# Gate products of 42 channels on the crosswise quarters of TensorE, next to the output products

**Profile.** How to read it: one execution, slowest core, us unless ns; L and a number is a source line. 1 busy time by engine, 2 the same in 40 slices (tenths; PEclk the granted TensorE clock), 3 DMA queues, 4 the chain that set the end, 5 groups by cost and what they waited for, 6 DMA issues and landing times. The chain is left out here.

```text
span 9187.9 us, 202861 instructions
## 1 busy us (share of the span) xinstructions
PE 8467.4 (92%) x82258; PEld 5525.6 (60%) x82258; DVE 8000.4 (87%) x11203; ACT 5173.3 (56%) x8027; POOL 1604.8 (17%) x1834
## 2 busy tenths in 40 slices
PE   0899989999899998998989999899998999899998
PEld 0566655656566664665656666565565666556565
DVE  7799988888799998879869999887887999898886
ACT  0455555576655556556765554656675555555666
POOL 0000003333300001232320000223341000023333
PEclk9899999999999998999999999999999999999999
DMA  4789876585688887557569887846667878765855
GB/s 113 173 189 197 188 195 205 175 259 152 169 188 192 188 196 224 165 179 240 168 166 196 190 191 167 256 157 213 197 178 158 179 171 179 178 208 182 258 150 156
DMA packets 1370028, 1719.03 MB, mean 187 GB/s; under 512 B 849788, under 2 KB 1081356, under 8 KB 1283852
## 3 DMA queue, kind: packets, MB, share of 16 engines
q1 hardware_dynamic: 1369100, 1706.04, 72.3%
HBM read 852.77 MB, written 514.86 MB: 149 GB/s over the span
## 5 line engine op out<-in xcount | busy, mean ns | idle before, releaser
L1181 DVE SCALAR_TENSOR_TENSOR F<-U,LW,F 106x512 f32<-106x512 f32 x2048 | 1537.2, 751 | 63.5
L1776 PE MATMUL ps<-fp,Dwr 128*128 128x512 f32 x6144 | 1548.8, 401 | 1.6 <-DVE tt L1544 1.6
L1776 PEld LDWEIGHTS ps<-fp,Dwr 128*128 128x128 f32 x6144 | 1115.2, 188 | 617.6 <-ACT x L1865 289.6
L1048 ACT ACTIVATE xr<-P 64x1024 fp32r<-64x1024 f32 x512 | 542.9, 1060 | 780.7 <-issue 770.6
L1865 ACT ACTIVATE x<-ps,cst 128x512 f32<-128x512 f32 x512 | 351.8, 687 | 1038.7 <-PE ps L1789 1034.2
L871 PE MATMUL ps<-P,WP 128*128 128x512 f32 x3072 | 859.9, 416 | 52.6 <-DMA H<-P 50.9
L1789 PE MATMUL ps<-XP,Cwr 128*128 128x512 f32 x3072 | 805.5, 399 | 82.2 <-DVE XP L1911 82.2
L871 PE MATMUL ps<-H,WP 128*128 128x512 f32 x3072 | 819.9, 402 | 0.0
L871 PEld LDWEIGHTS ps<-P,WP 128*128 128x128 f32 x3072 | 567.0, 191 | 391.5 <-issue 206.9
L1922 DVE SCALAR_TENSOR_TENSOR x<-fx,g,x 128x512 f32<-128x512 f32 x512 | 382.9, 748 | 467.3 <-ACT x L1865 467.0
L1424 PE MATMUL ps<-fp,Bwr 128*128 128x512 f32 x3072 | 774.9, 403 | 0.4 <-DVE tt L1544 0.3
(11 more groups left out here) (302 smaller groups left out, 16726.8 us busy)
## 6 DMA issues: line engine op xcount, KB each, us to landing
H<-P SPq DMA_DIRECT2D x512, 585.0 KB, 7.4
raw<-x SPq DMA_DIRECT2D x240, 640.0 KB, 9.5
fx_d<-fx SPq DMA_DIRECT2D x112, 1024.0 KB, 6.6
fl_d<-fp SPq DMA_DIRECT2D x112, 1024.0 KB, 6.9
fp<-fl_d SPq DMA_DIRECT2D x112, 1024.0 KB, 6.7
fx<-fx_d SPq DMA_DIRECT2D x112, 1024.0 KB, 5.4
XT<-xT SPq DMA_DIRECT2D x256, 256.0 KB, 7.5
x1h_d<-xo SPq DMA_DIRECT2D x256, 256.0 KB, 9.2
```

What stands on the lines that cost most here:

```text
L1048: ins = e.activation(xr[t % 2][hf], src, ACT.Copy)
L1181: ins = e.scalar_tensor_tensor(o, u, wd[0:106, i:i + 1], o, ALU.mult, ALU.add)
L1776: ins = e.matmul(bank(m)[:], Dwr[:, w, c:c + 128], fq[n % 2][x][:, s2, :], start=(s2 == 0 and w == 0 and x == 0), stop=False)
```

**Old kernel.**

- profiled execution, time: 9189.68 us
- its span: 9187.9 us
- busy, whole span: PE, DVE, ACT, POOL: 92%, 87%, 56%, 17%
- batch 0, layer 0, 330 to 1230 us: PE busy, DVE busy, ACT busy: 899.22, 879.24, 477.54 us
- the same stretch, matmul records of L898: 236 (4 a step: 59 steps)
- the same stretch, DVE's waits for PE: 1.5 us
- batch 3, layer 0, 7100 to 7950 us: PE busy, DVE busy, ACT busy: 848.66, 808.07, 447.32 us
- 7100 to 7940 us, matmul records of L898: 220 (4 a step: 55 steps)
- granted TensorE clock in both stretches: 1.00

**Task.**

```python
h = einsum('oi,bihw->bohw', w_in, gn(x))          # 64 -> 3 * 170 channels
gate, x_sp, x_fr = split(h, 3, axis=1)
sp = depthwise3x3(x_sp, w_dw)
fr = irfft2(rfft2(patches8x8(x_fr)) * fft_weight)
fused = gelu(gate) * (sp + fr)
x = x + einsum('oi,bihw->bohw', w_out, fused)     # 170 -> 64 channels
# layer 1: a state-space block along rows and one along columns, fused and added
```

**Modification.**

`gate42` takes its operands from the other half of the partitions: the product that goes to output partitions 0 to 63 reads partitions 64 to 127 of `FR` and `raw`, and the other way round. The column offset follows the shift of `raw`. The waits that stood in `wout(t - 1)` are made before `gate42(t)` for tiles 1 to 62, so that the two gate products and the two F42 products stand in the queue with no wait between them.

```diff
+            if 0 < t < NT - 1:
+                output_ready(t - 1)
             for p in range(2):
-                hf = slice(64 * p, 64 * p + 64)
-                ins = e.matmul(ps[5][hf, :], FR[hf, HID + 64:HID + 128],
-                               raw[st % 3][hf, 1 + 4 * p:5 + 4 * p, 128 * dt + 1 - p:128 * dt + 129 - p],
+                hf, other = slice(64 * p, 64 * p + 64), slice(64 - 64 * p, 128 - 64 * p)
+                ins = e.matmul(ps[5][hf, :], FR[other, HID + 64:HID + 128],
+                               raw[st % 3][other, 1 + 4 * p:5 + 4 * p, 128 * dt + p:128 * dt + 128 + p],
                                start=True, stop=True, skip_group_check=True)
             ins.then_inc(sem["gate42"], 1)
...
-        def wout(t):
-            if t < 0:
-                return
+        def output_ready(t):
             e.wait_ge(sem["fu"], 2 * (NT * b + t) + 2)
             if t:
                 e.wait_ge(sem["x1"], NT * b + t)
             if t < NT - 1:
                 e.wait_ge(sem["ad"], NT * b + t + 1)
+            e.wait_ge(sem["fu42"], NT * b + t + 1)
+
+        def wout(t):
+            if t < 0:
+                return
+            if t >= NT - 2:
+                output_ready(t)
             s = t % 2
             m = F128[s][:].rearrange("c i (q a w) -> c q a i w", q=2, w=64)
-            e.wait_ge(sem["fu42"], NT * b + t + 1)
```

**Outcome.** The kernel needs nearly the same time, 0.4% less.

| | before | after |
|---|---|---|
| median, 5 runs each | 9193.83 us (9186.68 to 9198.36) | 9156.75 us (9150.09 to 9159.53) |
| span of the profiled execution | 9187.9 us | 9153.2 us |
| PE busy, DVE busy, whole span | 8467.4, 8000.4 us | 8273.6, 7965.7 us |
| PE, DVE busy in 330 to 1230 us (batch 0) | 899.22, 879.24 us | 852.79, 879.18 us |
| PE, DVE busy in 7100 to 7900 us (batch 3) | 800.00, 761.83 us | 787.50, 780.36 us |

The ratio of after to before is 0.996, 95% interval 0.9945 to 0.9974. The kernel is faster by 37 us or 0.4%; the interval allows 24 to 51 us. The granted clock was 1.00 in these stretches in both kernels.

A forecast was written before the change was run, and what follows sets the result against it. TensorE was taken to run layer 0 without visible idle, VectorE nearly as long and limiting the gain. Batch 3's 25 to 31 us and batches 0 to 2's 0 to 9 made about 30 off 9188: 9158 us, range 9115 to 9180.

The forecast's parts named there:

- The overlap: Layer 0, gate and F42 products: four quarters run at once as in layer 1, TensorE's step about 0.8 us shorter.
- The moved waits: Layer 0, TensorE: the earlier wait for fu42 had ended some 7 us before, so it costs nothing.
- Batches 0 to 2: Layer 0: VectorE's chain already has the step's length; 0 to 0.05 us x 186, 0 to 9 us saved.
- The lower bound of the range: Batches 0 to 2: if VectorE only follows TensorE and can use its idle 0.35 us a step, another 65 us go.
- The two terms: About 30 us from all four batches, and another 65 us if VectorE could use its idle time in batches 0 to 2.
- Batch 3: Layer 0: VectorE's wait for the output products goes, 0.4 to 0.5 us x 62, 25 to 31 us saved.
- The way to no gain: Layer 0: quarters do not overlap, or later gate release delays p1 and p2; 0.1 us on 248 steps gives 9210 us.

**Why the prediction was right.**

The measured outcome, 37 us or 0.4% less, has one main cause: TensorE's step of layer 0 got 0.87 us shorter, and only batch 3 had room for it on VectorE. Batch 3 took 964.5 us for 63 steps before and 931.5 after, and that is 33.0 of the 34.7 us between the two profiled executions.

The path was forecast rightly: a gain on TensorE, bounded by VectorE, nearly all of it in batch 3. That the time came within 1.3 us of the 9158 us forecast is luck. The forecast took 30 us off 9188 us; measured were 37 us off 9193.83, so a saving 7 us too small met a start 6 us too low. The interval on the measured saving, 24 to 51 us, holds both 30 and 37.

- **The overlap.** The prediction put TensorE's saving at about 0.8 us a step, read from layer 1, where straight and crosswise products already ran at once. Measured: from the start of the gate products to the start of the 128-channel output products it was 1.84 us before and is 0.97 us after, so 0.87 us. With the gate products back on the straight quarters and all else of the change kept, the kernel took 9195.14 us (ratio 1.0002, 0.9993 to 1.0011), so the quarters carry the whole gain. The Trainium skill, "TensorEngine Tiling (Array Packing)", section "Tile-to-Partition Mapping", lists four tiles in the 64 x 64 mode, each with its own pair of input and output halves. The Trainium skill, same page, section "Tiling Modes", says that different tiles can load weights and multiply in parallel. This case's trace agrees, also with 42 of 64 rows in use in two of the four: the four products took 0.97 us together, where two took 0.86 or 0.98 us.
- **The moved waits.** They were called free, and are: with crosswise quarters and the waits in their old place the kernel took 9151.21 us (ratio 0.9957, 0.994 to 0.9974). They bring nothing either.
- **Batches 0 to 2.** The prediction gave them 0 to 9 us, because VectorE there has one more operation of 0.69 us a step and waited for TensorE only 1.5 us in 900. Measured: 1.1 us longer in all three together; with crosswise quarters and the waits in their old place they were 4.2 us shorter, so what there is stays near the 3 us by which one batch differs between executions. TensorE now waits 0.82 us ahead of `finv42`, the inverse transform of the 42 channels, until VectorE has read the output bank that it writes. That VectorE's chain is the bound was shown by cutting that one operation from 0.69 to 0.22 us: the changed kernel fell to 9071.4 us, and its three batches took 28 to 31 us less each. The same cut in the kernel before gave 10 us (9181.9 us), since TensorE then was the bound. The lower bound of the range allowed for VectorE using its 0.35 us of idle time a step; that idle time was still there after the change (900 - 879.18 us in 59 steps). 14.6 of these 20.8 us stand ahead of the second to ninth tap of the convolution, before and after alike, and each of these waits for the tap before it: they are gaps inside VectorE's own chain, not room. The two terms together, 30 and 65 us off 9188, make 9093 us and not the 9115 that was stated as the lower bound, so the bound did not follow from this sum.
- **Batch 3.** This term was sized too small. The prediction took VectorE's wait for the output products, 0.4 to 0.5 us a step, 25 to 31 us in all. Measured: 33.0 us, 0.52 us a step; a single step in the timeline of DVE, from one start of the products with the gates to the next, went from 15.29 us (7504.91 to 7520.20) to 14.72 us (7501.96 to 7516.68), 0.57 us. What makes the mean smaller is not shown. The size is known to some 3 us: over three executions with straight gate products (964.5, 967.6 and 966.6 us) and three with crosswise ones (931.5, 930.7 and 933.7 us), each of another kernel and alike in batch 3 but for the quarters and the place of the waits, the means of batch 3 differ by 34.3 us. The listed wait is counted from the end of the record before it. Without a wait, VectorE's next operation starts before that end, and this overlap is lost too when it has to wait. Timelines of DVE show it. The kernel before in batch 3:

```profile
7520.20 1.29 DVE L1165 TENSOR_TENSOR F<-ps,G 128x512 f32<-128x512 f32 x2
7521.47 0.87 DVE L1157 TENSOR_TENSOR Z<-ps,LW 128x680 f32<-128x680 f32 x1
7522.25 1.53 DVE L1181 SCALAR_TENSOR_TENSOR F<-U,LW,F 106x512 f32<-106x512 f32 x2
7524.19 1.39 DVE L1206 TENSOR_TENSOR xo<-ps,raw 64x512 f32<-64x512 f32 x2 [0.41 <-PE ps L953]
```

The kernel after in batch 3:

```profile
7516.68 1.28 DVE L1171 TENSOR_TENSOR F<-ps,G 128x512 f32<-128x512 f32 x2
7517.88 0.86 DVE L1163 TENSOR_TENSOR Z<-ps,LW 128x680 f32<-128x680 f32 x1
7518.65 1.53 DVE L1187 SCALAR_TENSOR_TENSOR F<-U,LW,F 106x512 f32<-106x512 f32 x2
7520.10 1.38 DVE L1212 TENSOR_TENSOR xo<-ps,raw 64x512 f32<-64x512 f32 x2
```

From the taps to the residual sum it is 1.94 us before and 1.45 after: 0.49 us, where the wait said 0.41. From the gated products to the spectral one it is 1.27 and 1.20: another 0.07 us that no wait was listed for. Together 0.56 of the 0.57 us. The spectral product reads what TensorE's `point` (L835) writes. Timeline of PE, before and then after:

```profile
7520.65 0.75 PE L835 MATMUL ps<-FR,xh 64*64 64x170 f32 x16
...
7516.42 0.75 PE L835 MATMUL ps<-FR,xh 64*64 64x170 f32 x16
```

Before, the spectral product starts 0.07 us after the end of that record (7521.40); after, 0.71 us after it (7517.17). So the 0.07 us are probably a short wait for TensorE that is not in the list; no run tests this.

- **The way to no gain** that was named, a later release of the gate products that delays ScalarE's first part of the input, `p1`, and so VectorE's second part, `p2`, did not occur: in layer 0 of batch 3 VectorE lists one wait for `p1`, of 1.6 us, before and after alike (waits of DVE, before from 7100 to 7940 us, after from 7100 to 7900).

```profile
DVE P L1148 <- ACT P L1140: 1.6, 1, 1.6
...
DVE P L1154 <- ACT P L1146: 1.6, 1, 1.6
```

The Trainium skill, same page, section "Performance Considerations", says: "Tiling speeds up TensorE but not PSUM evacuation". The trace agrees in where TensorE now stops: 0.87 us a step were gained, and 0.82 us of it in batch 0 became a wait for the VectorE operation that reads the output bank, whose two halves take 1.38 us there before and after alike. It does not make that reading the cause. The bound is VectorE's whole chain: shortening an operation that reads no PSUM, the statistics of the next batch, moved it by 0.47 us a step.

**What to carry to other kernels.**

When two engines have steps of nearly the same length, what a faster step of one is worth is the slack of the other, stage by stage: here four batches run the same code, and one extra operation of 0.69 us on VectorE decides between 33 us and next to nothing. Changing one of the two gave 37 or 10 us, changing both 121 us, so a small gain from the first of them is no reason to leave the second alone. Measure slack between starts of neighbouring operations, with and without the wait, and not by the listed wait alone.

**What the runs showed of the hardware.**

Straight and crosswise 64 x 64 quarters run at once although the straight products use 42 of their 64 rows: four float32 products of 512 columns took 0.97 us until the next product started, two of them alone 0.86 us (to another pair on the quarters) or 0.98 us (to the 128-row products). The cause of the 0.12 us between these two is not shown. Waits that are already met, standing between the two pairs in the program, cost nothing that can be seen: 0.97 us in that case too.
